# Split queries and keys of an attention staged in DRAM, and the maxima's scores of two heads at once in TensorE's row halves

## The diff under test

The three parts of queries and keys go to a DRAM buffer in 4 transfers a batch, and come back for each half batch in 12 transfers, each of three pairs of parts and four heads. The stack of half of the heads lies on partitions 0 to 71 with its shift rows behind, the other half's on 56 to 127 with its shift rows ahead. For the maxima, scores of two heads are made by two matmuls of 64 partitions each, on partitions 0 to 63 and 64 to 127, in two neighbouring PSUM banks, which hold eight of the nine pairs of parts; one reduction of 128x2x512 takes both maxima. The rings are now two pairs of banks for scores and 2 banks for shifted scores. In a slot TensorE makes two shifted scores, the weighted sums of the slot before, two more shifted scores, and then the two pairs of scores.

```diff
 HALF_HEADS = NHEADS // 2
-PAIRS = [(i, j) for i in range(3) for j in range(3)]
-ONES = len(PAIRS) * HD
+QUARTER = HALF_HEADS // 2
+TRIPLE = 3 * HD
+STACK_ROWS = (0, P - 3 * TRIPLE)
+MAIN_ROWS = (0, HALF_ROWS)
+SHIFT_ROWS = (3 * TRIPLE, P - 3 * TRIPLE - 3)
+COPIES = 4
+FIRST_COPY = (1, 0)
 SLOTS = 16
-RING = 3 + SLOTS * TILES
-SCORE_BANKS = 3
-SHIFTED_BANKS = 3
+PER_SLOT = TILES // 2
+RING = 2 + SLOTS * PER_SLOT
+SCORE_PAIRS = 2
+SHIFTED_BANKS = 2
 TAKE_V = 2
 TAKE_QK = 5
-QK = TAKE_QK * TILES + 1
-STACKS = 16 * (2 * len(PAIRS) + 1)
+QK = TAKE_QK * PER_SLOT + 1
+STACKS = 16 * 2 * 2 * 3
+STAGED = 16 * COPIES
+LOWERS = 16 * 6
+FILLS = 4
 def ring(b, n):
-    item = b[1] * RING + 2 + n
-    return item, 2 + item % SCORE_BANKS
-def score_place(slot, tile, with_qk):
-    n = slot * TILES + tile
+    item = b[1] * RING + 1 + n
+    return item, 2 + 2 * (item % SCORE_PAIRS)
+def score_place(slot, n, with_qk):
+    n += slot * PER_SLOT
     if slot >= TAKE_V:
         n += 1
-    return n + 2 if slot >= TAKE_QK and with_qk else n
+    return n + 1 if slot >= TAKE_QK and with_qk else n
+def score_heads(slot, n):
+    half, k = slot // HALF_HEADS, slot % HALF_HEADS // 2
+    return half * HALF_HEADS + k, slot % 2 * PER_SLOT + n
 def heads_fill(act, m, f):
-    wide = [HALF_ROWS, f.qs_words.shape[1]]
-    act.activation(f.qs_words[P - HALF_ROWS:P, :], m.zeros[P - HALF_ROWS:P, 0:1].to_broadcast(wide), ACT.Copy).then_inc(f.stack_cleared, 1)
-    act.activation(f.ks_words[P - HALF_ROWS:P, :], m.pair[P - HALF_ROWS:P, 0:1].to_broadcast(wide), ACT.Copy).then_inc(f.stack_cleared, 1)
+    upper, lower = slice(HALF_ROWS, P), slice(0, HALF_ROWS)
+    for h in range(2):
+        for words, value in ((f.qs_words, m.zeros), (f.ks_words, m.pair)):
+            for odd, part in enumerate((upper, lower)):
+                act.activation(words[part, h, :, odd, :], value[part, 0:1].unsqueeze(2).to_broadcast([HALF_ROWS, 2, QUARTER * S // 2]),
+                               ACT.Copy).then_inc(f.stack_cleared, 1)
...
     def take_qk(new, now):
         xt_ready(pe, s, new, stage)
+        value, bank = ring(now, QK) if now else (0, 2)
+        pe.wait_ge(f.ring_read, value + 1)
         for n, w in ((0, f.wq), (1, f.wk)):
-            value, bank = ring(now, QK + n) if now else (n, 2 + n)
-            pe.wait_ge(f.ring_read, value + 1)
-            pe.matmul(m.bank[bank][:, :], w[:, :], m.xt[:, new[1] % 2, 1:S + 1], start=True, stop=True).then_inc(f.ring_made, 1)
+            pe.matmul(m.bank[bank + n][:, :], w[:, :], m.xt[:, new[1] % 2, 1:S + 1], start=True, stop=True).then_inc(f.ring_made, 1)
     def take_v(now):
-        value, bank = ring(now, TAKE_V * TILES)
+        value, bank = ring(now, TAKE_V * PER_SLOT)
         xt = m.xt[:, now[1] % 2, 1:S + 1]
         pe.wait_ge(f.ring_read, value + 1)
         for t in range(TILES):
             last = pe.matmul(m.bank[bank][:, t * P:(t + 1) * P], xt[:, t * P:(t + 1) * P], f.wv[:, :], start=True, stop=True)
-        last.then_inc(f.ring_made, 1)
-    def scores(now, head, tile, with_qk):
-        value, bank = ring(now, score_place(head, tile, with_qk))
+        last.then_inc(f.ring_made, 2)
+    def scores(now, slot, n, with_qk):
+        value, bank = ring(now, score_place(slot, n, with_qk))
+        head, tile = score_heads(slot, n)
         h = now[1] % 2
         pe.wait_ge(f.ring_read, value + 1)
-        pe.matmul(m.bank[bank][:, :], f.qs[:, h, head, tile * P:(tile + 1) * P], f.ks[:, h, head, :],
-                  start=True, stop=True).then_inc(f.ring_made, 1)
+        for odd in range(2):
+            rows_of, at = slice(MAIN_ROWS[odd], MAIN_ROWS[odd] + HALF_ROWS), head + odd * QUARTER
+            pe.matmul(m.bank[bank + odd][:, :], f.qs[rows_of, h, at, tile * P:(tile + 1) * P], f.ks[rows_of, h, at, :],
+                      start=True, stop=True).then_inc(f.ring_made, 1)
     def shifted_scores(b, slot, j):
         group, tile, h = slot // 4, slot % 4, b[1] % 2
         item, head = (b[1] * SLOTS + slot) * 4 + j, 4 * group + j
         if item >= SHIFTED_BANKS:
             pe.wait_ge(f.exps, item + 1 - SHIFTED_BANKS)
-        pe.matmul(m.bank[5 + item % SHIFTED_BANKS][:, :], f.ks[:, h, head, tile * P:(tile + 1) * P], f.qs[:, h, head, :],
+        pe.matmul(m.bank[6 + item % SHIFTED_BANKS][:, :], f.ks[:, h, head, tile * P:(tile + 1) * P], f.qs[:, h, head, :],
                   start=True, stop=True).then_inc(f.scored, 1)
...
-            for tile in range(TILES):
-                if now:
-                    scores(now, slot, tile, bool(new))
-                if former and tile == 0 and slot % HALF_HEADS == 0:
-                    pe.wait_ge(f.lowered[slot // HALF_HEADS], count(former, 48, 48))
-                if former:
-                    shifted_scores(former, slot, tile)
-                if former and slot and tile == 2:
+            if former:
+                if slot % HALF_HEADS == 0:
+                    pe.wait_ge(f.lowered[slot // HALF_HEADS], count(former, LOWERS, LOWERS))
+                shifted_scores(former, slot, 0)
+                shifted_scores(former, slot, 1)
+                if slot:
                     weighted_sums(former, slot - 1)
+                shifted_scores(former, slot, 2)
+                shifted_scores(former, slot, 3)
+            if now:
+                for n in range(PER_SLOT):
+                    scores(now, slot, n, bool(new))
             if new and slot == TAKE_QK - 1:
                 if former:
...
     def highs(new, now):
         if new[1]:
-            for half in range(2):
-                act.wait_ge(f.stacked[half], count(new, STACKS, 0))
+            act.wait_ge(f.staged, count(new, STAGED, 0))
+        value, bank = ring(now, QK) if now else (0, 2)
         for n in range(2):
-            value, bank = ring(now, QK + n) if now else (n, 2 + n)
-            act.wait_ge(f.ring_made, value + 1)
-            act.activation(f.part[:, n, 0, :], m.bank[bank][:, :], ACT.Copy).then_inc(f.highs, 1)
+            act.wait_ge(f.ring_made, 2 * value + n + 1)
...
-    def maxima(now, head, with_qk):
-        for tile in range(TILES):
-            value, bank = ring(now, score_place(head, tile, with_qk))
-            dve.wait_ge(f.ring_made, value + 1)
-            dve.reduce_max(f.maxima[:, tile, head:head + 1], m.bank[bank][:, :], AX_X).then_inc(f.ring_read, 1)
-        if head % HALF_HEADS == HALF_HEADS - 1:
-            dve.wait_ge(f.ring_read, value + 1 + SCORE_BANKS)
+    def maxima(now, slot, with_qk):
+        for n in range(PER_SLOT):
+            value, bank = ring(now, score_place(slot, n, with_qk))
+            head, tile = score_heads(slot, n)
+            dve.wait_ge(f.ring_made, 2 * (value + 1))
+            dve.reduce_max(f.maxima[:, tile, head:head + QUARTER + 1:QUARTER], m.banks[:, bank:bank + 2, :], AX_X).then_inc(f.ring_read, 1)
+        if slot % HALF_HEADS == HALF_HEADS - 1:
+            dve.wait_ge(f.ring_read, value + 1 + SCORE_PAIRS)
             dve.nop().then_inc(f.half_maxima, 1)
     def rest_of_maxima(b, half):
...
 def heads_sync(sp, nc, m, s, f, stage):
-    def stack(b, half):
-        h, heads = b[1] % 2, slice(half * HALF_HEADS, (half + 1) * HALF_HEADS)
-        free, high, other = count(b, 4 * SLOTS, 2 * SLOTS * (half + 1)), count(b, 2, 2), count(b, 1, 1)
-        sp.wait_ge(f.scored, free)
-        rows_of = slice(half * HALF_HEADS * HD, (half + 1) * HALF_HEADS * HD)
+    def staging(b, n, copy):
+        return f.parts, ((b[1] % 2 * 2 + n) * COPIES + copy) * P * S
+    def stage_parts(b):
+        high, other = count(b, 2, 2), count(b, 1, 1)
+        if b[1] >= 2:
+            for half in range(2):
+                sp.wait_ge(f.stacked[half], count(b, STACKS, -STACKS))
         for part, (made, value) in enumerate(((f.highs, high), (f.middles, other), (f.parted, other))):
             sp.wait_ge(made, value)
-            for pair, parts in enumerate(PAIRS):
-                for n, stacked in ((0, f.qs), (1, f.ks)):
-                    if parts[n] == part:
-                        if b[1] == 0 and (pair + 1) * HD > HALF_ROWS:
-                            sp.wait_ge(f.stack_cleared, 3)
-                        sp.dma_start(stacked[pair * HD:(pair + 1) * HD, h, heads, :],
-                                     f.part[rows_of, n, part, :]).then_inc(f.stacked[half], 16)
-        sp.dma_start(f.qs[ONES:ONES + 3, h, heads, :], f.nothing[0:3, :].unsqueeze(1).to_broadcast([3, HALF_HEADS, S])).then_inc(f.stacked[half], 16)
+            for copy in (part + 1, 0) if part == 2 else (part + 1,):
+                scratch, at = staging(b, 0, copy)
+                sp.dma_start(bass.AP(tensor=scratch, offset=at, ap=[[S, P], [COPIES * P * S, 2], [1, S]]),
+                             f.part[:, :, part, :]).then_inc(f.staged, 16)
+    def stack(b, half):
+        h = b[1] % 2
+        sp.wait_ge(f.scored, count(b, 4 * SLOTS, 2 * SLOTS * (half + 1)))
+        sp.wait_ge(f.staged, count(b, STAGED, STAGED))
+        if b[1] < 2:
```

(87 more changed lines are left out.)

## The computation

```python
x = x + _L0_attn_b_ref(_layernorm(x, axis=-1), Wq, Wk, Wv)

def _L0_attn_b_ref(x, Wq, Wk, Wv):      # N, S, D = 8, 512, 128; H = 16; hd = 8
    q = (x @ Wq.T).reshape(N, S, H, hd).transpose(0, 2, 1, 3)
    k = (x @ Wk.T).reshape(N, S, H, hd).transpose(0, 2, 1, 3)
    v = (x @ Wv.T).reshape(N, S, H, hd).transpose(0, 2, 1, 3)
    energy = jnp.einsum('nhqd,nhkd->nhqk', q, k)
    attn = jax.nn.softmax(energy / jnp.sqrt(jnp.float32(hd)), axis=3)
    out = jnp.einsum('nhql,nhld->nhqd', attn, v)
    return out.transpose(0, 2, 1, 3).reshape(N, S, D)
```

## The kernel as it stood

| | |
|---|---|
| time, median of 3 runs | 2128.82 us (2126.25 to 2129.69) |
| profiled execution, its time and its span | 2124.0 us, 2121.9 us |
| busy share of the span | PE 76%, DVE 77%, ACT 50%, POOL 50% |
| first maximum, first shifted score | 328.6 us, 377.9 us |
| last maximum, last shifted score (starts) | 772.8 us, 817.1 us |
| 600 to 640 us: busy PE, DVE, ACT | 35.88, 31.38, 26.56 of 40 us, clock 1.00 |
| first of the two fills of the stacks (L1016) | 7.0 us, from 306.9 us |

### One profiled run, no edit

How to read it: one execution, slowest core, us unless ns; L and a number is a source line. 1 busy time by engine, 2 the same in 40 slices (tenths; PEclk the granted TensorE clock), 3 DMA queues, 4 the chain that set the end, 5 groups by cost and what they waited for, 6 DMA issues and landing times. The chain is left out here.

```text
span 2121.9 us, 28380 instructions
## 1 busy us (share of the span) xinstructions
PE 1620.5 (76%) x8355; PEld 956.1 (45%) x8402; DVE 1624.1 (77%) x3342; ACT 1066.9 (50%) x2018; POOL 1069.8 (50%) x874
## 2 busy tenths in 40 slices
PE   4635966899999996985555975898898898784792
PEld 2325961233332333983345862443444344343791
DVE  6986567888888873556886675899999999997564
ACT  4441660566666674655762643544544544530461
POOL 5644771222221113672317774666666666675776
PEclk9665985999999997996876986999899899995896
DMA  8803233333333301222003540000000000000453
GB/s 249 131 0 46 79 91 61 43 42 43 41 45 47 47 2 36 65 79 82 0 0 105 152 122 23 0 1 0 1 1 0 0 0 0 0 0 21 121 169 102
DMA packets 150618, 108.69 MB, mean 51 GB/s; under 512 B 16744, under 2 KB 141936, under 8 KB 150352
## 3 DMA queue, kind: packets, MB, share of 16 engines
q1 hardware_dynamic: 137296, 80.00, 18.4%
q0 software_dynamic: 13184, 27.06, 4.0%
HBM read 42.97 MB, written 44.38 MB: 41 GB/s over the span
## 5 line engine op out<-in xcount | busy, mean ns | idle before, releaser
L1848 POOL TENSOR_TENSOR m_hc<-m_state,bc 128x512 f32<-128x512 f32 x256 | 355.0, 1388 | 213.4 <-DVE m_state L1782 213.4
L1207 DVE TENSOR_REDUCE maxima<-banks 128x1 f32<-128x512 f32 x512 | 320.3, 680 | 33.8 <-PE banks L1044 22.8
L1160 ACT ACTIVATE h_p<-banks 128x512 f32<-128x512 f32 x512 | 274.7, 597 | 114.0 <-PE banks L1052 112.2
L1782 DVE TENSOR_TENSOR_SCAN m_state<-banks,m_drive 128x512 f32<-128x512 f32 x256 | 310.2, 1212 | 24.6 <-ACT banks L1707 22.6
L1707 ACT ACTIVATE banks<-banks,rates 128x512 f32<-128x512 f32 x256 | 168.6, 661 | 309.6 <-PE banks L1544 308.7
L432 ACT ACTIVATE hid<-banks,slot 128x128 f32<-128x128 f32 x708 | 211.0, 366 | 142.9 <-PE banks L351 142.4
L351 PE MATMUL banks<-xt,slot 128*128 128x128 f32 x1416 | 217.8, 291 | 24.2 <-issue 20.3
L1044 PE MATMUL banks<-ks,qs 128*128 128x512 bf16 x470 | 190.9, 409 | 38.0 <-DMA qs<-nothing 22.1
L359 PE MATMUL banks<-slot,hid 128*128 128x128 f32 x1416 | 206.4, 281 | 0.0
L351 PEld LDWEIGHTS banks<-xt,slot 128*128 128x128 f32 x1416 | 190.3, 203 | 32.2 <-issue 28.0
L621 DVE TENSOR_TENSOR ys<-banks,slot 128x128 f32<-128x128 f32 x262 | 76.2, 291 | 167.7 <-PE banks L359 163.0
(11 more groups left out here) (629 smaller groups left out, 3156.6 us busy)
## 6 DMA issues: line engine op xcount, KB each, us to landing
xg<-sorted_x SPq DMA_DIRECT2D x38, 256.0 KB
sorted_y<-ys SPq DMA_DIRECT2D x38, 256.0 KB
qs<-part SPq DMA_DIRECT2D x144, 64.0 KB
ks<-part SPq DMA_DIRECT2D x144, 64.0 KB
sorted_x<-zeros SPq DMA_DIRECT2D x3, 1984.0 KB, 15.6
xg<-rows SPq DMA_DIRECT2D x20, 258.0 KB
t1w<-in_t1w SPq DMA_DIRECT2D x16, 256.0 KB, 5.0
yg<-home SPq DMA_DIRECT2D x16, 256.0 KB
```

The source lines that it names most:

```text
L1160: act.activation(f.p[:, slot % 2, j, :], m.bank[5 + item % SHIFTED_BANKS][:, :], ACT.Exp, scale=1.0 / math.sqrt(HD)).then_inc(f.exps, 1)
L1207: dve.reduce_max(f.maxima[:, tile, head:head + 1], m.bank[bank][:, :], AX_X).then_inc(f.ring_read, 1)
L1782: dve.tensor_tensor_scan(f.state[:, n % 4, :], m.bank[2 + n % 2][:, :], f.drive[:, n % 4, :], 0.0, ALU.mult, ALU.add).then_inc(f.states, 1)
L1848: pool.tensor_tensor(f.hc[:, n % 8, :], f.state[:, n % 4, :], f.bc[:, now[1] % 2, 1, :], ALU.mult).then_inc(f.weighed, 1)
```

## Forecast, written ahead of the run

No engine was taken as full: TensorE, issuing in order, makes VectorE and ScalarE wait for each other. Gains of 21 (full rounds), 3 (maxima round) and 3 (start), less 4 (last round), gave -23 us: 2106 us, 8 in 10 between 2072 and 2138.

## Measured

The kernel now needs 0.7% more time.

The changed kernel took 2145.03 us (median of 6 runs, 2138.96 to 2150.78) beside 2128.54 us for the kernel before: a ratio of 1.007, with a 95% interval of 1.005 to 1.009, or 16.5 us more. The profiled execution had a span of 2144.0 us for 2121.9 us. Its head-attention stage splits at four moments that both traces show: the first maximum, the first shifted score, the last maximum and the last exponential (all starts, in us). The round with maxima only lies between the first two, the seven full rounds between the second and third, the last round behind them.

What follows compares the result with a forecast made beforehand.

Steps and rivals of the forecast that it cites:

- VectorE saves about 2.9 us a round: Maxima of the full rounds: a pair read at once costs 1.13 us for 1.22, saving 2.9 us of VectorE a round.
- how fast VectorE catches up after its statistics and sums: Seven full rounds of the head attention: VectorE catching up faster gains about 3 us a round, 21 in seven.
- the bare slot hardly gains: Loop of exponentials with two banks for three: a slot costs about 2.75 us; two weighted sums stood 2.83 us apart.
- Freeing TensorE of 32 matmul slots a round: Full rounds: row halves running at the same time free 32 matmul slots of TensorE, which isn't the limit; no gain counted.
- The transfers through DRAM are off the path but for the first stacks: Start of the head attention: first stacks wait for only half of the fills, worth about 3 us once.
- The round with maxima only gives 3 us: Round of maxima ahead of the seven full rounds: it was to get 3 us shorter.
- The last round loses about 4 us: Last round of the head attention, exponentials only: it was to get about 4 us longer.
- the way to 2150 us: Full rounds, rival: ScalarE starves at every interruption, slot 3.7 us, round 59 us, time 2150 us; chance of slower 0.24.

## Afterwards

### Why the prediction was wrong

The main cause of the 16.5 us: PSUM was split anew, 4 banks for scores and 2 for the shifted scores that ScalarE empties, for 3 and 3, with an order in the slot to match. The kernel before with this split and this order and nothing else of the change took 2139.77 us, 9.8 us or 0.43% (0.19 to 0.67) more than the kernel before. Its trace has seven full rounds of the same length as the changed kernel (398.6 and 398.9 us, for 394.9) and nearly the same last round (51.0 and 52.4 us, for 44.7). In the last round ScalarE starves (it waited 13.1 us for its scores, for 3.7): a bare slot, one with no other work in it, takes 2.88 us for 2.40, and with three banks and the sums one score later, in that round alone, the round fell from 52.4 to 45.0 us. In the full rounds a gain and a loss cancel. Call the stretch from the weighted sums of a round's second slot to those of its fifteenth its inside, and the stretch from there to the second slot of the next round the passage. The seven insides gained 15.0 us. The six passages lost 15.1 us: TensorE, with the scores last in a slot, waits there longer for VectorE, and its granted clock fell in five of them. The ends of the stretch lost the other 3.9 us. The second cause is the start: the first maximum came at 336.3 us for 328.6, because the stacking transfers kept only 0.19 of the DMA engines busy, the share of 3 of 16. With 8 outer steps in place of 3 the share was 0.41 to 0.49, the first maximum came at 330.6 us, and the ratio was 1.0027 for 1.007.

- **VectorE saves about 2.9 us a round by reading two maxima at once.** Nearly right: its busy time for a round's maxima fell by 2.5 us, from 40.1 to 37.6.
- **What gains is how fast VectorE catches up after its statistics and sums, about 3 us a round, 21 in seven.** This is the step that failed. The seven rounds lost 4.0 us. A gain of nearly that size was there inside the rounds (about 2.4 us in each of the first six, 15.0 in seven), but the faster read had no part in it: with the same split and order, and scores over all rows, an inside took 43.0 us with single maxima and 43.0 with paired ones, for 44.6 before and 42.2 with the row halves. So 1.6 us a round came from the split and the order, 0.8 from the row halves, and VectorE's saving became idle time (27.1 us ahead of its maxima in 170 us, for 10.8). And the passages between rounds, for which the prediction had no term, took 14.0 us for 12.7 at the full clock. In the kernel before, the new order alone made them 14.0 us too, two banks for the shifted scores alone 12.9. Behind the last sums TensorE stood idle for 1.83 us until VectorE had read the last maxima and added; before it was 0.81 us.
- **The granted clock** stands nowhere in the prediction. In the trace of the changed kernel it was at the lower level for some 3 to 7 us in five of the six passages, which took 14.8 to 16.6 us for 14.0 in the sixth, 7.3 us more in all. In the kernel before it fell in none of the six. TensorE had stood idle for the same 1.83 us ahead of a fall at 444 us and in the passage at 672 to 674 us where the clock stayed. So why it falls in one and not in another stays open, and no run here removes the falls. How long it stays low is also what differs between traces of the same rounds: 398.9, 401.2 and 402.3 us, with insides of 292.4 us in all three.
- **With two banks and the sums ahead of the third shifted score a slot costs 2.75 us, for 2.83 before; the bare slot hardly gains.** The loop was the right one, the size was off: sums, matmul, two exponentials and the second score came to 2.88 us in the trace. That is 0.13 us more, and it turned a small gain of the bare slot into a small loss.
- **Freeing TensorE of 32 matmul slots a round is worth nothing, as it isn't the limit.** Right in the main. The halves did run side by side (0.61 us for four scores, 1.03 over all rows). That frees 47 us of TensorE in seven rounds, and only 6.0 us of it shortened them. The Trainium skill, TensorEngine Tiling (Array Packing), Gotcha 1, says that row tiling increases the pressure on PSUM. The traces agree in kind: each pair takes two banks at once, and with a bank fewer left for the shifted scores, the kernel before took 2167.19 us (ratio 1.018).
- **The transfers through DRAM are off the path but for the first stacks, which come about 3 us earlier because they wait for half of the fills.** Off the path in the rounds, yes: TensorE waited for such a transfer once, ahead of its very first scores. But the start came 7.7 us later. Half of the fills did end by about 314 us. The stacks then waited for the parts to land in DRAM and were first issued at 317.5 us. They moved 74 to 86 GB/s on a DMA share of 0.19, and the scores started 9.9 us after the twelfth was issued. The source ran over 3 parts first and 8 channels second. Turned round, the share was 0.41 to 0.49 and that gap 4.0 us. Even so the first maximum, at 330.6 us, was no earlier than in the five traces of kernels that stack directly (328.6 to 332.0 us), so the 3 us from half of the fills did not come. The Trainium skill, DMA: Bandwidth & Descriptors, section on why a DMA increments its semaphore by 16, says that a transfer is spread over the largest number of engines up to 16 that divides the slowest dimension of both sides. For 3 source steps against 24 rows that is 3, and for 8 against 24 it is 8. The trace agrees with the first by its share of 0.19, and with the second by its rise to 0.41 to 0.49.
- **The round with maxima only gives 3 us.** It gave 0.9. VectorE was faster in it (its last pair started at 380.6 us, 44.3 us after the first), but the next round opened only at 384.7 us: TensorE now makes the shifted scores first in a slot, and these waited 4.4 us for the lowering, which is issued as 6 transfers in 3.77 us for 3 in 2.07.
- **The last round loses about 4 us.** The direction was right and the size too small: it lost 7.7. In the kernel before, taking the third bank away made it 55.5 us for 44.7, and the new order alone 46.6.
- **The range ends at 2138 us, and the way to 2150 us is that two banks and the coarser order starve ScalarE until a slot takes 3.7 us.** The time came near that rival's by another way: bare slots took 2.88 us. It came out 7 us above the range because a gain of 21 us didn't come and the start turned from plus 3 to minus 7.7.

The fourth bank for the scores is worth far more than anything the prediction priced. Two banks for the shifted scores and the new order, with 3 banks for the scores, cost 55.0 us in the full rounds (449.9 for 394.9). The fourth bank gave 51 us of it back.

### What to carry to other kernels

When one in-order engine feeds two others through rings of banks, price each ring by what the feeder issues in a row: a ring shorter than that run makes it wait in the middle and starves the other consumer (here 449.9 us with 3 banks for four scores in a row, 398.6 with 4). A faster instruction on one consumer gains nothing while the other consumer's loop sets the pace (43.0 us inside a round with single and with paired maxima), so price the loop with its bank count first and drop all terms off it. Price the passages between rounds by themselves: what comes last in a slot decides what the feeder waits for there, and here they took back all that was gained inside. And look at the DMA share of a merged transfer, not at the number of transfers or its packet size: fewer and larger ones were slower here because of the outermost dimension.

### What the runs showed of the hardware that was not expected

- Transfers of 96 KB in 24 rows of 4 KB, read from DRAM with 3 outer steps, kept 0.18 to 0.20 of the DMA engines busy at 74 to 86 GB/s. The direct transfers of 64 KB in pieces of 1 KB kept 0.47 to 0.57 busy at 80 to 115 GB/s. With the same transfers and 8 outer steps it was 0.41 to 0.49 at 100 to 166 GB/s.
- Four 64-row matmuls of 512 columns took 0.61 us on alternate row halves, the same four over all rows 1.03 us. The saving of 0.42 us a slot, 47 us in seven full rounds, shortened them by 6.0 us outside the passages between rounds.
- Two costs of waiting in one loop did not add: 26.6 and 49.0 us alone, 55.0 together.
- In rounds that repeat the same work the granted clock fell to its lower level in some passages and not in others. With the full clock the passage from the fifteenth slot of a round to the second of the next took 14.03 and 14.04 us in two traces, with falls 14.7 to 16.6 us, while the rest of each of the first six rounds agreed within 0.2 us (42.2 to 42.3) from round to round and from trace to trace.
